# Four 32-column matmuls for each coefficient spread, earlier first loads, and corner tiles made in one go

**Trace summary.** How to read it: one execution, slowest core, us unless ns; L and a number is a source line. 1 busy time by engine, 2 the same in 40 slices (tenths; PEclk the granted TensorE clock), 3 DMA queues, 4 the chain that set the end, 5 groups by cost and what they waited for, 6 DMA issues and landing times. The chain is left out here.

```text
span 4044.9 us, 73484 instructions
## 1 busy us (share of the span) xinstructions
PE 3545.2 (88%) x24988; PEld 1092.0 (27%) x25016; DVE 3117.7 (77%) x3139; ACT 712.0 (18%) x779; POOL 2182.2 (54%) x1159
## 2 busy tenths in 40 slices
PE   3865899999999968998777659999999999599969
PEld 2232122222222213443222212222222222144423
DVE  5868788888888866776466878888888888477754
ACT  1366000000000022112434630000000000211134
POOL 3373677877778752221015637787777778322200
PEclk8987999999999989999888879999999999799989
DMA  5877999999999962000887879999999999401016
GB/s 161 215 293 285 303 320 312 312 315 313 312 314 309 316 207 69 24 24 0 227 223 210 335 267 306 309 313 312 308 312 317 311 314 312 159 25 30 12 42 185
DMA packets 294443, 933.84 MB, mean 231 GB/s; under 512 B 47320, under 2 KB 80160, under 8 KB 292256
## 3 DMA queue, kind: packets, MB, share of 16 engines
q1 hardware_dynamic: 293440, 931.38, 72.8%
q10 hardware_dynamic: 864, 0.54, 0.0%
HBM read 742.92 MB, written 153.41 MB: 222 GB/s over the span
## 5 line engine op out<-in xcount | busy, mean ns | idle before, releaser
L1663 DVE SCALAR_TENSOR_TENSOR arena<-ps,arena 128x1024 f32<-128x1024 f32 x1536 | 1789.6, 1217 | 268.0 <-PE ps L1244 227.2
L845 POOL TENSOR_TENSOR arena<-arena 128x1024 f32<-128x1024 f32 x768 | 1664.3, 2188 | 554.6 <-PE ps L1270 301.8
L1270 PE MATMUL ps<-arena,wq 128*32 128x512 f32 (+1 forms) x10752 | 1320.2, 602 | 8.1 <-POOL arena L845 8.1
L1244 PE MATMUL ps<-arena,sel 108*128 108x512 bf16 (+1 forms) x3072 | 842.8, 384 | 25.8 <-DVE arena L1593 13.9
L1270 PEld LDWEIGHTS ps<-arena,wq 128*32 128x32 f32 (+1 forms) x10752 | 272.5, 109 | 683.1 <-issue 615.7
L1244 PEld LDWEIGHTS ps<-arena,sel 108*128 108x128 bf16 (+1 forms) x3072 | 205.8, 97 | 929.6 <-DVE arena L1663 552.3
L1317 PE MATMUL ps<-arena,conv1T 128*128 128x512 f32 x768 | 352.6, 621 | 107.5 <-POOL arena L477 83.9
L1006 ACT ACTIVATE arena<-ps 128x512 f32<-128x512 f32 x128 | 76.5, 598 | 2053.1 <-PE ps L1270 2053.1
L472 POOL TENSOR_TENSOR arena<-arena 128x576 f32<-128x576 f32 x32 | 46.3, 1447 | 539.1 <-DVE arena L472 439.7
L1317 PE MATMUL ps<-arena,conv2T 128*128 128x512 f32 x768 | 335.5, 593 | 0.0
L808 POOL TENSOR_TENSOR X<-arena 128x1024 f32<-128x1024 f32 x32 | 77.7, 2427 | 324.2 <-DVE arena L1570 324.2
(11 more groups left out here) (182 smaller groups left out, 2445.3 us busy)
## 6 DMA issues: line engine op xcount, KB each, us to landing
arena<-offset_halves SPq DMA_DIRECT2D x768, 512.0 KB, 7.5
arena<-padded_images SPq DMA_DIRECT2D x1024, 164.8 KB, 5.7
padded_images<-arena SPq DMA_DIRECT2D x128, 528.0 KB, 5.4
arena<-padded_images SPq DMA_DIRECT2D x128, 494.2 KB, 6.3
arena<-in_x_dram SPq DMA_DIRECT2D x88, 384.0 KB, 9.3
arena<-arena SPq DMA_DIRECT2D x64, 438.4 KB, 7.5
offset_splits<-arena SPq DMA_DIRECT2D x32, 768.0 KB, 4.0
arena<-corners SPq DMA_DIRECT2D x128, 148.5 KB, 2.8
```

The source lines that it names most:

```text
L845: po.tensor_tensor(A[x % NA], cf[t % NCF], window(1 + kind, b, tap), ALU.mult)\
L1244: last = nc.tensor.matmul(banks(2 * (n % RING) + h), sel[0:k_rows, tap, b % GP, :], st[kind][e][0:k_rows, PX1 * h:PX1 * h + PX1], start=Tr ...
L1270: last = nc.tensor.matmul(rows(banks(6 + b % 2))[C * q:C * q + C], weights, source, start=of_unit < 2, stop=of_unit >= NITEMS // GB - 2)
L1663: stt(out=A[x % NA], in0=rows(banks(2 * (n % RING), 2)), scalar=0.0, in1=window(1 + kind, b, tap), op0=ALU.max, op1=ALU.mult).then_inc(dve ...
```

**Starting point.**

| what | value |
| --- | --- |
| measured time, median of 3 (lowest, highest) | 4043.98 us (4027.56, 4049.63) |
| profiled execution: its time, its span | 4046.7 us, 4044.9 us |
| TensorE matmuls | 3545.2 us busy (88%), 24988 instructions |
| VectorE | 3117.7 us busy (77%) |
| GpSimd | 2182.2 us busy (54%) |
| ScalarE | 712.0 us busy (18%) |
| data queue (q1) | 931.38 MB, 72.8% of 16 engines |

**Task.**

```python
# layer 1: offsets within one pixel, nine taps, bilinear samples, then a dense sum
off = jnp.clip(conv2d(x, w_off, b_off, pad=1, dil=1), -1.0, 1.0)
...
samp = gather(y0, x0) * w00 + gather(y0, x0 + 1) * w01 + gather(y0 + 1, x0) * w10 + gather(y0 + 1, x0 + 1) * w11
out = jnp.einsum('bckhw,ock->bohw', samp, w_def.reshape(w_def.shape[0], C, K * K)) + b_def[None, :, None, None]
...
# layer 2: corners of each 2 x 2 pixel block, transposed
ll, ch, cv, cd = _haar_dwt(x)
t = jnp.stack([jnp.swapaxes(s, -1, -2) for s in (ll, ch, cv, cd)], axis=2).reshape(B, C4, H // 2, W // 2)
t = _conv2d(t, dw_w, dw_b, groups=C4, pad=1)
t = _conv2d(t, pw_w, pw_b, groups=1, pad=0)
t = jax.nn.gelu(_conv2d(t, cv_w, cv_b, groups=1, pad=1), approximate=False)
...
x = x + _L0_conv_ref(_gn(x), ...)
x = x + _L1_conv_ref(_gn(x), ...)
x = x + _L2_conv_ref(_gn(x), ...)
x = x + _L3_conv_ref(_gn(x), ...)
```

**Modification.** The spread of one half of a coefficient, one bf16 matmul of 128 columns, becomes four of 32 columns, each into its own 32 partitions of the same PSUM bank. All spreads now read 108 rows; for the kind that had 36 rows, the other rows are cleared by GpSimd once per group, and the load waits for that. In the queue, the first images and split terms of the chunk loop are issued one offset tile sooner, and the first six coefficient loads go ahead of the last stores of split terms, after a wait for the last products. The third layer makes all eight corner tiles ahead of the outputs of its first convolution, where three of them were made between those outputs.

```diff
--- before.py
+++ after.py
@@ -308,6 +308,7 @@
         stk_loaded = [sem(f"stk_loaded{e}") for e in range(GB // GP)]
         img_loaded = [sem(f"img_loaded{u}") for u in range(2)]
         spread = sem("spread")
+        rest_cleared = sem("rest_cleared")
         cf_loaded = [sem(f"cf_loaded{k}") for k in range(NCF)]
         halves_stored = [sem(f"halves_stored{u}") for u in range(2)]
         perms_turned = sem("perms_turned")
@@ -482,7 +483,7 @@
 
 
         CORNERS_FOR = [min(2 * n + 3, NS) for n in range(N2)]
-        CORNERS_BY = [min(2 * n + 5, NS) for n in range(N2)]
+        CORNERS_BY = [NS] * N2
 
         def corner_pixels(b, n, par, k):
             xs = X[C * b:C * b + C, n * 2 * R2 + PADR:(n + 1) * 2 * R2 + PADR, :]\
@@ -626,29 +627,33 @@
                 for i in range(N0 + 1):
                     if i + 2 < N0:
                         store_images(i + 2)
-                    if i == N0 - 1:
+                    if i == N0 - 2:
                         for k, tile in ((2, E[1]), (3, F[1])):
                             n = LW if k == 2 else LW - 1
                             sy.dma_start(img_d[k, :, (H + 1) * LW:(H + 1) * LW + n], tile[:, R0 * LW:R0 * LW + n])\
                               .then_inc(last_rows_stored, 16)
+                    if i:
+                        store_halves(i - 1)
+                    if i == N0 - 2:
                         hold(sy, last_rows_stored, 16 * 2 * (g + 1))
                         for u in range(2):
                             hold(sy, imgs_stored[u], IMG0 * (1 + N0 // 2 * (g + 1)))
                         hold(sy, off_conv, 2 + N0 * (g + 1))
                         for k in range(2):
                             hold(sy, stk_stored[k][0], STK0 * (1 + N0 // 2 * g + 2))
+                        hold(sy, rest_cleared, g + 1)
                         load_splits(0, g * N0, 0)
                         load_images(0, g * N0, 0)
-                    if i:
-                        store_halves(i - 1)
+                    if i == N0:
+                        for u in range(2):
+                            hold(sy, halves_stored[u], HLV0 * (1 + N0 // 2 * (g + 1)))
+                        hold(sy, prods_ready, 1 + N0 * (g + 1))
+                        for s in range(STEPS):
+                            load_coefficients(0, g * N0, 0, s)
                     if i < N0:
                         store_splits(0, i)
                     if i:
                         store_splits(1, i - 1)
-                for u in range(2):
-                    hold(sy, halves_stored[u], HLV0 * (1 + N0 // 2 * (g + 1)))
-                for s in range(STEPS):
-                    load_coefficients(0, g * N0, 0, s)
                 for u in range(2):
                     for k in range(2):
                         hold(sy, stk_stored[k][u], STK0 * (1 + N0 // 2 * (g + 1)))
@@ -829,6 +834,13 @@
                         po.tensor_tensor(F[u][:, 0:EROWS * LW - 1], E[u][:, 1:EROWS * LW], E[u][:, 0:EROWS * LW - 1],
                                          ALU.subtract).then_inc(diffs_ready, 1)
 
+
+                for u in range(2):
+                    hold(po, imgs_stored[u], IMG0 * (1 + N0 // 2 * (g + 1)))
+                hold(po, last_rows_stored, 16 * 2 * (g + 1))
+                for e in range(GB // GP):
+                    last = po.memset(st[1][e], 0.0)
+                last.then_inc(rest_cleared, 1)
                 for u in range(2):
                     for k in range(2):
                         hold(po, stk_stored[k][u], STK0 * (1 + N0 // 2 * (g + 1)))
@@ -1240,9 +1252,10 @@
                         pe.wait_ge(stk_loaded[e], 16 * 3 * (c + 1))
                     pe.wait_ge(dve_prod, TILE_VE * c + n + 1)
                     for h in range(HALVES):
-                        k_rows = VE_ROWS if kind else STKROWS
-                        last = nc.tensor.matmul(banks(2 * (n % RING) + h), sel[0:k_rows, tap, b % GP, :],
-                                                st[kind][e][0:k_rows, PX1 * h:PX1 * h + PX1], start=True, stop=True)
+                        for q in range(4):
+                            last = nc.tensor.matmul(banks(2 * (n % RING) + h)[C * q:C * q + C],
+                                                    sel[0:STKROWS, tap, b % GP, C * q:C * q + C],
+                                                    st[kind][e][0:STKROWS, PX1 * h:PX1 * h + PX1], start=True, stop=True)
                     last.then_inc(spread, 1)
 
                 def sum_item(c, n):
```

**Outcome.** The kernel needs nearly the same time, 0.47% more.

The changed kernel takes 4058.09 us (median of 20 runs, 4044.85 to 4071.86), the kernel before 4038.3 us (20 runs). The ratio is 1.0047, with a 95% interval of 1.0035 to 1.006: slower by half a per cent, where 3977 us was forecast.

The account below looks back on a forecast made before the run. The prediction took the DMA engines, at a share of 0.99, to bound the chunk loop. Spreads 35, early loads 10 and corner tiles 22 us sum to 67 us, so 3977 us, with a range of 3900 to 4020.

Parts of the forecast that it names:

- The sum of 67 us: Whole kernel: 35 us from the chunk loop's spreads, 10 us from earlier loads, 22 us from the third layer's corner tiles.
- the added clearing: Rows cleared by GpSimd once per group: said to lie in its idle time, with no cost in the sum.
- The spreads: Chunk loop: TensorE saves 2.6 us a chunk, perhaps twice that; the DMA engines allow 1.1 us, times 32: 35 us.
- The limit of 64.3 us: Chunk loop: with its bytes unchanged and a DMA share of 0.99, a chunk can hardly fall below 64.3 us.
- The other road, to 3880 us: Chunk loop: if the DMA engines can go faster, TensorE's 2.6 to 5 us a chunk come through; time near 3880.
- The corner tiles: Third layer: making all tiles first removes most of TensorE's 12.55 us wait for a corner tile; 22 us for two groups.
- The early loads: Start of the chunk loop: first coefficient loads go out some 5 us sooner; 10 us for two groups.
- The rival for slower: Chunk loop: spreads with own weight loads issue at the sums' pace, 1.86 us for 16; 600 us in all; slower 0.07.

**Why the prediction was wrong.**

The main cause of the outcome is where a loop lies in the load queue's program. The change gave SyncE, the engine that issues the loads, two more instructions per group of images, each a wait. That moved the second group's chunk loop, 194 instructions that branch back once per chunk, from instruction 1140 to 1144, and from then on each turn fetched about five packets of instructions and issued no load for 9 to 12 us. The DMA engines, which the loop needs all the time, fell from 313 GB/s before to 290, and the second group's loop took 1137.7 us instead of 1070.0, while the first group's became 25 us shorter. With the same change and those instructions taken out again the kernel took 3970.5 us instead of 4058.1; the kernel before, with two idle waits per group put into that queue, took 4125.0 instead of 4041.3. The position costs 84 to 88 us by these medians, with either form of the spreads on TensorE. Why instruction 1144 is a bad place and 1140 is not stays open: only these two places of the second loop were tried, and the first group's loop moved from 411 to 413 without harm.

The Trainium skill describes such a stall at a branch. "Runtime: NRT & Kernel Launch", section "Instruction fetch mechanics": "A taken branch whose target isn't in the current 2-page window forces a DMA fetch of the target page before execution can continue". The trace agrees in that four of the five packets of a turn fall into the 16 us around the gap at the branch. How wide the window is no run here shows.

Point by point:

- **The step that failed: the two waits added to the load queue were put at nothing.** The sum of 67 us held work and waits for data alone, and took the gain of a chunk times 32, as if the chunks of both groups would gain. It counted the added clearing as lying in GpSimd's idle time, which is so (1.84 us, with GpSimd idle for 21 us before it and 39 us after), and gave the instructions in the load queue no price. Through the place of the loop behind them they were the largest term, +84 to +88 us, against gains of 67 to 71 us in all, and the 16 chunks of the second group lost time.
- **The spreads: right in kind; the size rests on two slips.** It was said that TensorE would save 2.6 us a chunk or twice that, that the DMA engines at a share of 0.99 would let through 1.1 us, and that this was worth 35 us. Alone the spreads gave 47.4 us, with an interval of 31 to 57, so 35 us is not refuted. TensorE's busy time per chunk fell from 65.6 to 60.2 us, that is by the doubled figure; the 1.06 us taken for four wide matmuls was the longer of two values that alternate, with 0.97 us, and the sums became 0.14 us shorter. The limit of 64.3 us doesn't follow from a share of 0.99: 0.99 of 65.5 us is 64.8 us, which would be worth about 21 us. With the spreads alone a chunk took 64.5 and 64.2 us in the two groups at 319 and 322 GB/s, and in the changed kernel's first group 63.2 us at 324 GB/s, at a busy share of 0.99 to 1.00. So the rate rose from 313 GB/s at a share that hardly moved, and 0.99 was no measure of what was left. The other road, to 3880 us, did not open: TensorE now waits, with the DMA engines busy all the time.
- **The corner tiles: right, and undersized.** 22 us were forecast for making all corner tiles of the third layer first; with this and the early loads, but the old spreads, the stretch from the end of the chunk loop to the third layer's second convolution became 15.0 and 14.4 us shorter in the two groups. The wait of 12.55 us ahead of the second output went away.
- **The early loads: wrong.** 10 us were forecast because the first coefficients would go out 5 us sooner. Counted from the loop's first spreads they went out some 3.5 us sooner, and GpSimd's first product began some 6 us later, since a store that it waits for was queued behind them (in the kernel with these loads and the old spreads it began at 425.98 instead of 419.17 us); over the chunk loop nothing was left of either.
- **The rival for slower: right in its sign alone.** It was that weight loads would slow the spreads to 1.86 us for 16. They took 0.86 us. The kernel became slower by another way.

That the gains without the misplaced loop come out near 67 us is in part luck. The change without its cost in the queue gave 70.8 us (66 to 87 us by the interval), and the spreads alone and the rest alone gave 47.4 and 19.6 us, together 67.0; but more from spreads and corner tiles than forecast made up for the loads that gave nothing and for some 10 us of the corner tiles' gain that the measured time doesn't show, and each of these times is uncertain by some 10 us.

**What to carry to other kernels.**

Before a loop is called slower for what its engines do, look at the instruction queues of that stretch: packets where there were none, and a gap in the issues at the branch, suggest that the loop's place in the program costs time; putting idle waits ahead of it in the old kernel, or taking some out of the new one, is the test. Two waits more per group outweighed a tuned inner loop here. Compare code that is repeated (here the two groups of images) with itself: the same body at two speeds isn't explained by its arithmetic. A load that is moved up in a shared queue also moves behind it every store that somebody waits for.

**What the runs showed of the hardware.**

- Four instructions more ahead of a loop of 194 on SyncE turned no instruction packets in a stretch of 500 us into 35 or 36, and cost 84 us over the 15 turns of one loop, 5.6 us a turn. That is less than the 8 to 12 us of each gap; the transfers go on for a part of it, as the share of 0.50 in the 16 us around one gap shows.
- Sixteen bf16 matmuls of 32 columns, four side by side, took 0.86 us, where four of 128 columns took 0.97 or 1.06 us, among f32 matmuls of 32 columns; and the sums behind them also became shorter, 1.72 us for 1.86. The Trainium skill, "TensorEngine Tiling (Array Packing)", "Key Properties", says that changing the tiling mode drains TensorE; the trace agrees in that time went from both sides of each change of width once there was none, though no run here shows a drain as such.
- A DMA share of 0.98 did not mean that nothing more could be moved: the same mix of transfers went from 313 GB/s to between 317 and 324 GB/s, at shares of 0.99 to 1.00, when TensorE's spreads and sums became shorter.
